# First mixture's results added inside the second attention, its weights loaded earlier, and the row buffer blanked from the payload buffer

### What is the reference?

```python
x = x + tanh(g_xattn[0]) * attention_0(ctx, layernorm(x))     # 16 heads of 64
x = x + tanh(g_ffn[0])   * mixture_0(layernorm(x))            # 8 experts, 2 a row, gelu, 512 hidden
x = x + tanh(g_xattn[1]) * attention_1(layernorm(x), ctx)     # 16 heads of 8
x = x + tanh(g_ffn[1])   * mixture_1(layernorm(x))            # 8 experts, 2 a row, silu gate, 256 hidden
return x
```

### Which lines change?

The first mixture's results are added in the set-up only for the first four groups. The other twelve are summed on GpSimd, added on VectorE, measured and given their factors within the second attention's loop, two groups in each even step, their factors finished in the odd step behind it. The second attention's weights are loaded on SyncE's queue, one in each of the first eight blocks of the first mixture, instead of on ScalarE's queue in the set-up. The row buffer is blanked from the first payload buffer, which is zeroed for it: 32 transfers of 16 rows for each partition in one piece, ahead of the first mixture's weights, instead of 64 transfers that repeat one blank row eight times, behind them. The routing's first writes to the payload and slot buffers wait for that blanking.

```diff
-BLANK_ROWS = 8
+BLANK_ROWS = 16
 class RowFactors:            # now for one or two kinds of rows, from a first chunk on
-    def __init__(self, nc, sem, rows, stats, mean, rstd, tmp):
+    def __init__(self, nc, sem, rows, stats, mean, rstd, tmp, first=0):
...
+        self.steps = 40 if kinds == 2 else 22
 # routing, where a round first writes its slots and its payload
         if exists(h - self.ring, self.ROUNDS):
             vec.wait_ge(*self.sent_before(h))
+        elif self.cleared is not None:
+            vec.wait_ge(*self.cleared)
 # attention_0
-    blank = sb("a0_blank", [P, PW])
+    routing.cleared = (blanked, 16 * BLANKS)
+    blank = routing.payload(0)[:].rearrange("p t k c -> p (t k c)")
...
-        scratch_on_sync(sp)
         sp.wait_ge(blank_ready, 1)
         for span in rows_dram.rearrange("(n p r) c -> n p (r c)", p=P, r=BLANK_ROWS):
-            sp.dma_start(span.rearrange("p (r c) -> p r c", c=PW), blank[:].unsqueeze(1).broadcast_to([P, BLANK_ROWS, PW])).then_inc(blanked, 16)
+            sp.dma_start(span, blank).then_inc(blanked, 16)
+        scratch_on_sync(sp)
...
-                    if isinstance(sending, int) and sending == 0:
-                        pool.wait_ge(blanked, 16 * BLANKS)
 # SecondWeights.on_sync, called for each block b of the first mixture
+        if 0 <= b < len(self.attention.loads):
+            self.attention.on_sync(sp, b)
 # the adding of a mixture's results, now a class whose steps are placed by its callers
+class Combine:
+    RING = 4
...
+    def load(self, sp, g):
+        if g >= self.RING:
+            sp.wait_ge(self.summed, g - self.RING + 1)
+        for k in range(2):
+            sp.dma_start(self.pairs[g % self.RING][:, k, :, :], self.kept[:, k, TT * g:TT * (g + 1), :]).then_inc(self.pairs_in[g % self.RING], 16)
+    def sum(self, pool, g):
+        pool.wait_ge(self.pairs_in[g % self.RING], 32 * (g // self.RING + 1))
+        if g >= 2:
+            pool.wait_ge(self.added, g - 1)
+        self.nc.gpsimd.tensor_tensor(self.sums[g % 2][:], self.pairs[g % self.RING][:, 0, :, :], self.pairs[g % self.RING][:, 1, :, :],
+                                     ALU.add).then_inc(self.summed, 1)
+    def add(self, vec, g):
+        vec.wait_ge(self.summed, g + 1)
+        self.nc.vector.tensor_tensor(self.tiles(g), self.sums[g % 2][:], self.tiles(g), ALU.add).then_inc(self.added, 1)
 # attention_1, set-up
+    AHEAD = 4
+    adding = Combine(nc, stack, new_sem, "m0", pairs_dram, x_sb)
+    later_factors = RowFactors(nc, sem, (x_sb,), stats, mean, rstd, tmp, first=AHEAD * TT // RowFactors.CHUNK)
...
-            for dst, src in loads:
-                act.dma_start(dst[:], src).then_inc(weights_in, 16)
             factors_scalar(act)
...
-            add_on_vector(vec)
+            for g in range(AHEAD):
+                adding.add(vec, g)
+                vec.wait_ge(adding.added, g + 1)
+                for t in range(TT * g, TT * (g + 1)):
+                    last = nc.vector.bn_stats(stats[:, t, :], x_sb[:, t, :])
+                last.then_inc(stats_written, 1)
 # attention_1, loop
+    def added_at(g):
+        return AHEAD + g if g >= 0 and g % 2 == 0 and AHEAD + g < NM else None
+    def factors_at(g):
+        c = (AHEAD + g - 1) * TT // RowFactors.CHUNK
+        return c if g >= 0 and g % 2 == 1 and c * RowFactors.CHUNK < NT else None
...
+                    if g + 2 >= AHEAD:                                    # ScalarE, before it normalises group g + 2
+                        act.wait_ge(recentred, (g + 2 - AHEAD) // 2 + 1)
...
+                if added_at(g) is not None and u in (0, 3):               # GpSimd
+                    adding.sum(pool, added_at(g) + u // 3)
+                if factors_at(g) is not None and u in (0, 1, 2):
+                    later_factors.newton(nc.gpsimd, pool, factors_at(g), False, u)
...
+                if added_at(g) is not None:                               # VectorE
+                    c = added_at(g)
+                    if u in (1, 4):
+                        adding.add(vec, c + u // 4)
+                    if u in (2, 5):
+                        vec.wait_ge(adding.added, c + u // 5 + 1)
+                        for t in range(TT):
+                            later_factors.tile_stats(vec, c * TT // RowFactors.CHUNK, TT * (u // 5) + t)
+                    if u in (6, 7):
+                        later_factors.moments(vec, c * TT // RowFactors.CHUNK, u - 6)
+                if factors_at(g) is not None and u == 4:
+                    tiles = later_factors.tiles(factors_at(g))
+                    vec.wait_ge(later_factors.chain, later_factors.at(factors_at(g), 22))
+                    nc.vector.scalar_tensor_tensor(recentre[:, tiles], mean[:, tiles], -1.0, rstd[:, tiles], ALU.mult, ALU.mult).then_inc(recentred, 1)
```

More of the change, by code:

```diff
@@ L86 @@
     CHUNK = 8
-    STEPS = 40
     GUESS = 1597463007.0
-    def __init__(self, nc, sem, rows, stats, mean, rstd, tmp):
[L91 to L94, removed]
+    def __init__(self, nc, sem, rows, stats, mean, rstd, tmp, first=0):
+        kinds = len(rows)
+        self.nc, self.rows, self.kinds, self.first = nc, rows, slice(0, kinds), first
+        self.steps = 40 if kinds == 2 else 22
+        self.stats = stats.rearrange("p (k t) s -> p k t s", k=kinds)
+        self.mean, self.rstd = (a.rearrange("p (k t) -> p k t", k=kinds) for a in (mean, rstd))
+        width = kinds * self.CHUNK
+        part = [tmp[:, 0, width * i:width * (i + 1)].rearrange("p (k t) -> p k t", k=kinds) for i in range(7)]
         self.gap, self.var, self.arg, self.root, self.minus_half, self.square, self.three_halves = part
@@ L102, in tile_stats, with at @@
         tile = self.CHUNK * c + t
-        for k in range(2):
+        for k in range(len(self.rows)):
             last = self.nc.vector.bn_stats(self.stats[:, k, tile, :], self.rows[k][:, tile, :])
         last.then_inc(self.seen, 1)
+    def at(self, c, n):
+        return self.steps * (c - self.first) + n
     def link(self, queue, c, n, instruction):
         instruction.then_inc(self.chain, 1)
-        queue.wait_ge(self.chain, self.STEPS * c + n)
+        queue.wait_ge(self.chain, self.at(c, n))
     def begin(self, vec):
@@ L117, in moments @@
         if half == 0:
-            vec.wait_ge(self.seen, self.CHUNK * (c + 1))
+            vec.wait_ge(self.seen, self.CHUNK * (c - self.first + 1))
             self.link(vec, c, 1, v.tensor_tensor(mean, m_even, m_odd, ALU.add))
@@ L141, in newton @@
         to = self.rstd[:, :, self.tiles(c)] if part == 2 and not again else root
-        queue.wait_ge(self.chain, self.STEPS * c + n)
+        queue.wait_ge(self.chain, self.at(c, n))
         self.link(queue, c, n + 1, engine.tensor_tensor(square, root, root, ALU.mult))
         self.link(queue, c, n + 2, engine.tensor_tensor(square, square, minus_half, ALU.mult))
-        if c == 0 and part == 0 and not again:
+        if c == self.first and part == 0 and not again:
             queue.wait_ge(self.const_done, 1)
@@ L459, in number @@
             pool.wait_ge(*self.sent_before(h))
+        elif self.cleared is not None:
+            pool.wait_ge(*self.cleared)
         if exists(h - 1, self.ROUNDS):
@@ L1265, in _ @@
     def _(pool):
-        nc.gpsimd.memset(blank[:], 0.0).then_inc(blank_ready, 1)
+        nc.gpsimd.memset(blank, 0.0).then_inc(blank_ready, 1)
         routing.begin_on_pool(pool)
@@ L1403, in routing_constants, with __init__, sb, on_sync @@
     return names, on_pool
+class AttentionWeights:
+    def __init__(self, nc, stack, sem, wq1, bq1, wk1, bk1, wv1, bv1, wo1, bo1):
+        def sb(name, shape):
+            return stack.enter_context(nc.sbuf_tensor("a1_" + name, shape, F32))
+        self.w_query, self.w_key, self.w_value, self.w_out = (sb(n, [P, P]) for n in ("w_query", "w_key", "w_value", "w_out"))
+        self.b_query, self.b_key, self.b_value = (sb(n, [P, 1]) for n in ("b_query", "b_key", "b_value"))
+        self.b_out = sb("b_out", [P, P])
+        self.weights_in = sem("a1_weights_in")
+        self.loads = [(self.w_query, wq1), (self.w_key, wk1), (self.w_value, wv1), (self.w_out, wo1),
+                      (self.b_query, bq1.rearrange("(p a) -> p a", a=1)), (self.b_key, bk1.rearrange("(p a) -> p a", a=1)),
+                      (self.b_value, bv1.rearrange("(p a) -> p a", a=1)),
+                      (self.b_out, bo1.rearrange("(a n) -> a n", a=1).broadcast_to([P, P]))]
+    def on_sync(self, sp, i):
+        dst, src = self.loads[i]
+        sp.dma_start(dst[:], src).then_inc(self.weights_in, 16)
 class SecondWeights:
@@ L1411, with __init__ @@
     LOAD_AT, TURN_AT = (4, 8, 12), 4
-    def __init__(self, nc, stack, new_sem, w1_1, w3_1, w2_1, gate1, ident, router):
-        self.nc, self.ident, self.router = nc, ident, router
+    def __init__(self, nc, stack, new_sem, w1_1, w3_1, w2_1, gate1, ident, router, attention):
+        self.nc, self.ident, self.router, self.attention = nc, ident, router, attention
```

(75 more changed lines are left out.)

21 lines of the change are left out of this document (11 added, 10 removed).

### What did one profiled run look like?

One profiled execution on the slowest core, in us unless ns is written; L12 is line 12 of the kernel. 1 busy time (PEld: TensorE's weight loads), 2 busy tenths in 40 slices (PEclk: granted clock), 3 DMA queues, 4 the chain that ended last, 5 costly groups with the idle time before them and its releaser, 6 DMA issues. The chain is left out here.

```text
span 2145.3 us, 46907 instructions
## 1 busy us (share of the span) xinstructions
PE 1845.6 (86%) x14121; PEld 1699.3 (79%) x14121; DVE 1443.6 (67%) x3714; ACT 1509.4 (70%) x4578; POOL 1146.9 (53%) x1426
## 2 busy tenths in 40 slices
PE   4999999999999999996199998099999999549990
PEld 3899999999999999996189998067777777449990
DVE  4688888887878777775334443657777777537762
ACT  2788888888888888885078886177677776337770
POOL 3443446555454636454535556443466666647774
PEclk7899999999999999999599999599999999669995
DMA  4999980000000000000198774500000000158877
GB/s 120 191 142 162 161 142 15 8 11 12 7 15 4 19 1 18 5 16 16 40 312 260 229 226 125 163 1 1 6 20 21 20 20 21 39 145 256 252 224 235
DMA packets 197901, 197.49 MB, mean 92 GB/s; under 512 B 17886, under 2 KB 168821, under 8 KB 197568
## 3 DMA queue, kind: packets, MB, share of 16 engines
q1 hardware_dynamic: 166272, 152.92, 30.3%
q0 software_dynamic: 17664, 33.88, 4.6%
q10 hardware_dynamic: 13760, 8.20, 1.3%
HBM read 119.68 MB, written 81.28 MB: 94 GB/s over the span
## 5 line engine op out<-in xcount | busy, mean ns | idle before, releaser
L1284 POOL TENSOR_TENSOR a_probs<-a_exps,a_rsums 128x512 f32<-128x512 f32 x256 | 266.2, 1040 | 363.3 <-DVE a_rsums L1168 329.2
L1141 ACT ACTIVATE a_exps<-a_p_scores,a_negmax 128x128 f32<-128x128 f32 x1024 | 364.7, 377 | 6.9 <-DVE a_negmax L1172 6.8
L482 POOL DMA_INDIRECT rows_dram<-a_r_payload,a_r_slots x256 | 256.7, 1003 | 80.1 <-issue 55.4
L1026 PE MATMUL a_p_scores<-a_kvT,a_queries 128*128 128x128 f32 x2048 | 270.4, 275 | 0.0
L1026 PEld LDWEIGHTS a_p_scores<-a_kvT,a_queries 128*128 128x128 f32 x2048 | 251.4, 192 | 0.0
L2139 POOL TENSOR_TENSOR a_key_heads<-a_keys,a_head_mask 128x512 f32<-128x512 f32 x128 | 132.9, 1038 | 184.4 <-PE a_p_scores L1947 171.9
L1177 DVE TENSOR_TENSOR a_probsT_lo<-a_p_probsT,a_probsT_hi 128x512 fp32r<-128x512 f32 x256 | 176.7, 690 | 65.2 <-ACT a_probsT_hi L1126 62.4
L1141 ACT ACTIVATION_READ_ACCUMULATOR a_exps<-a_p_scores,a_negmax 128x1 f32 x1024 | 220.4, 215 | 0.0
L1184 DVE TENSOR_TENSOR a_attended_lo<-a_p_attended,a_attended_hi 128x512 fp32r<-128x512 f32 x256 | 176.5, 690 | 53.6 <-ACT a_attended_hi L1133 53.0
L1706 POOL DMA_INDIRECT pairs_dram<-m0x_result,m0x_targets x142 | 143.7, 1012 | 127.3 <-ACT m0x_result L1649 78.3
L1133 ACT CAST a_attended_hi<-a_p_attended 128x512 fp32r<-128x512 f32 x256 | 151.3, 591 | 82.7 <-PE a_p_attended L985 72.0
(11 more groups left out here) (339 smaller groups left out, 5720.6 us busy)
## 6 DMA issues: line engine op xcount, KB each, us to landing
m0x_weights<-m_weights_dram SPq DMA_DIRECT2D x71, 514.0 KB
rows_dram<-a_blank SPq DMA_DIRECT2D x64, 520.0 KB
m1x_weights<-m_weights_dram SPq DMA_DIRECT2D x71, 384.0 KB, 3.6
m0x_rows<-rows_dram SPq DMA_DIRECT2D x71, 130.0 KB, 2.8
m1x_rows<-rows_dram SPq DMA_DIRECT2D x71, 130.0 KB
m0c_pairs<-pairs_dram SPq DMA_DIRECT2D x32, 256.0 KB, 3.7
m1c_pairs<-pairs_dram SPq DMA_DIRECT2D x32, 256.0 KB, 6.1
x_sb<-in_x_dram SPq DMA_DIRECT2D x8, 512.0 KB, 8.6
```

The costliest lines, as they stand in the source:

```text
L482: pool.indirect_dma_start(out=self.rows_dram, out_offset=bass.IndirectOffsetOnAxis(ap=self.slots(h)[:, t, k:k + 1], axis=0), in_=self.payl ...
L1026: last = nc.tensor.matmul(p_scores[u % 2][:, i, :], queries[:, 4 * half + i, b, :, :], kvT[j][:, b, :, :], start=True, stop=True)
L1141: last = nc.scalar.activation(exps[u % 2][:, i, :], p_scores[u % 2][:, i, :], ACT.Exp, bias=negmax[u % 2][:, i:i + 1], accum_out=sums[u % ...
L1284: nc.gpsimd.tensor_tensor(probs[us % 2][:], exps[us % 2][:], rsums[us % 2][:].unsqueeze(2).broadcast_to([P, 4, P]), ALU.mult).then_inc(pro ...
```

### How long did it take before?

| | us |
|---|---|
| median of 3 runs | 2163.63 |
| lowest to highest | 2159.13 to 2169.04 |
| the profiled execution | 2147.04 |
| its span in the profile | 2145.3 |
| TensorE (matmul) busy | 1845.6 (86%) |
| ScalarE busy | 1509.4 (70%) |
| VectorE busy | 1443.6 (67%) |
| GpSimd busy | 1146.9 (53%) |

### What did the forecast say?

The passage was taken to be on the path, ScalarE waiting until VectorE had added all sixteen groups. 28 us saved less 6 us charged in the loop gave 22 us: 2163.6 - 22 = 2142 us, range 2130 to 2158.

### What happened to the run time?

Change in run time: -0.23%.

| | kernel before, us | changed kernel, us | ratio, 95% interval |
|---|---|---|---|
| the comparison of record, 20 runs each | 2163.18 | 2157.50 (2151.78 to 2164.79) | 0.9977 (0.9969 to 0.9986) |
| on a second chip, 14 and 4 runs | 2143.67 | 2156.29 (2154.13 to 2158.06) | 1.0060 (1.0043 to 1.0077) |

The change made the kernel 5.7 us faster where the kernel before takes 2163 us, and 12.6 us slower on a chip where that takes 2144 us; the changed kernel takes the same on both. Of the 22 us that were forecast, about a quarter came on the first chip and nothing on the second. The profiled execution of the changed kernel took 2155.08 us, like its timed runs; that of the kernel before, 2147.04 us, is like the second chip's. So the two first traces are most likely not from equal chips, and their difference of 8.0 us is not the measured one.

A forecast was written before the change was run, and what follows sets the result against it.

The forecast's parts named there:

- 28 us saved in the passage from the first mixture to the second attention: Passage from first mixture to second attention: about 4 us of weight waiting and 24 us of twelve groups go, together 28.
- 6 us given back in the second attention's loop: Second attention's loop: most of 39 us moved onto VectorE hides, but delayed maxima sometimes reach TensorE; 6 us charged.
- next to nothing lost elsewhere: Outside passage and loop: weight loads in the first mixture cost 1 us or less, the new blanking waits nothing.
- VectorE's idle time at about 68 us over the twelve groups: Second attention's loop: VectorE has about 68 us idle over some 300 us, so most of the moved work hides.
- the six factor chains: Second attention's loop: six small chains of factors move onto VectorE, estimated at 2.5 us each.
- The forecast's own way to the other side: Second attention's loop: all 39 us delay it in full, 28 saved become 11 lost, 2175 us; slower by over 0.5%: 0.05.
- 4 of waiting for weights: Passage: VectorE starts weight work at 1352.32 though the first sum was ready at 1348.31; earlier loading saves about 4 us.
- 24 of twelve groups: Passage: twelve of sixteen groups leave, each an add of 1.13 and statistics of 0.87 us, saving 24 us.
- The eight weight loads at the head of the first mixture: Head of the first mixture: eight weight loads placed there cost 1 us or less.
- The blanking: Opening of the first attention: larger pieces sent before the expert weights end earlier; new waits cost nothing, nothing is gained.

### Why was the prediction wrong?

**What was forecast.** 28 us saved in the passage from the first mixture to the second attention, 6 us given back in the second attention's loop, next to nothing lost elsewhere: 2142 us. Measured: 2157.5 us, ratio to the kernel before 0.9977 (0.9969 to 0.9986): a gain of 5.7 us in place of 22, at the very end of the range of 2130 to 2158. That it lies inside is luck: what the traces explain adds up to 10 us lost, not gained, and the rest comes from a difference between chips that the forecast did not have (below). On a chip where the kernel before is quicker the change made it 12.6 us slower, 1.0060 (1.0043 to 1.0077).

**The main cause: the second attention's loop gives 28 us back, not 6.** With all adding in the loop left out, the changed kernel took 2129.5 us instead of 2157.5. The step that failed is the one that put VectorE's idle time at about 68 us over the twelve groups and concluded that most of the added work hides in it, so that 6 us are enough. That idle time was an average over unlike units; a step of the loop takes one group of 512 rows in eight of them, 0 to 7. In an even step the kernel before shows VectorE waiting 0.76 to 1.67 us for TensorE's scores before it takes their maximum, which opens a unit, up to unit 5, and not at all from unit 6 until unit 5 of the odd step behind: there its own work, routing included, is the limit. The change puts the second statistics in unit 5 and the moments (mean and variance of each row) in 6 and 7. In a later even step these units grew from 5.03, 3.42 and 3.62 us to 5.79, 4.44 and 4.51, and in each of the six even steps with added work by 2.6 to 2.9 us together, some 16 us in all. What filled the waits was nearly free: with adds and statistics alone in the loop, about 19 us of VectorE work, the kernel took 2132.2 us, 2.7 more than without any; with the moments, about 11.5 us of work, it took 2144.0 us, 11.8 more. Each of these medians stands for four or five runs that scatter by 9 to 14 us, so single differences are good to some us.

**A term that was missing: GpSimd.** The forecast put the six factor chains on VectorE alone, at an estimate of 2.5 us each that came from no row. On VectorE the traces show ten operations of moments a chain, 1.9 us; the Newton steps, an iteration for a reciprocal root, run on GpSimd. They cost the last 13.5 us (2157.5 against 2144.0 us without them). They were queued ahead of the scatters at the head of the odd steps and waited up to 7.4 us for the moments; GpSimd then ran without a gap, and small VectorE operations stalled behind it, one for 3.02 us instead of 0.17. The three odd steps that have scatters from their head rose from 25.8 to between 30.2 and 31.3 us. TensorE's mean granted clock in them was 0.91 to 0.94 instead of 1.00, but in the changed kernel's first trace VectorE waits for no scores there until the last unit, so the lower clock did not set their length up to that unit; what it costs behind them, as where it was 0.50, its lower level, from 1603 to 1609 us and a unit took 5.44 us instead of 2.81, was not separated. The Trainium skill, in "SBUF — State Buffer", section "SBUF: two separate sides", says that VectorE and GpSimd share one pair of ports under an exclusive lock that is held for a whole instruction, for which a VectorE operation with two inputs in SBUF contends with a GpSimd operation that reads SBUF, and that the loser blocks. The trace agrees as to the stall, and shows it outlasting single instructions: 3.02 us, across three of GpSimd.

**The proof that place is the cause.** With all of the same work, but the adds in units 0 and 1, the statistics in 2 and 3 and the moments in 4, and GpSimd's sums ahead of them, the kernel took 2135.6 us, 21.9 less than the changed kernel, ratio 0.9868 (0.9846 to 0.9891) to the kernel before. The move takes away both costs at once: the work beyond VectorE's waits, and GpSimd's wait for the moments. What the loop still costs there, 2135.6 - 2129.5 = 6.1 us, is about the charge that the forecast had made: it fits work that lies in the waits, and in the change as it stood about half of it did not. The forecast's own way to the other side, all the added work paid for in full and 11 us lost, came close in number to the 12.6 us lost on the second chip, but not for its reason: 12 us were lost ahead of the passage, and the same work in another place is not paid for in full.

**What was right.** The size of the passage from mixture to attention: 28 us were forecast, 4 of waiting for weights and 24 of twelve groups, and the traces of one chip show 28.4 us (52.8 to 24.4 us). The two first traces, 29.1 us apart, show the terms: 5.4 us less until the first add, 22.9 for the twelve groups, and 0.8 in the shorter chain of factors behind them.

**Two smaller terms that were mis-sized.** The eight weight loads at the head of the first mixture were forecast at 1 us or less. On one chip the start of the ninth scatter, counted from the first, moved from 15.5 to 19.0 us, and the distance stayed at 3 to 4 us until the last one. SyncE's queue in the changed kernel's trace from that chip shows why:

```profile
1079.60 0.35 SPq L1587 DMA_DIRECT2D m0x_weights<-m_weights_dram  x1
1079.99 0.43 SPq L1436 DMA_DIRECT2D a_w_query<-in_L_xattn_wq_dram  x1
1081.18 0.34 SPq L1583 DMA_DIRECT2D m0x_rows<-rows_dram  x1
```

The loads stand between a block's weights and the next block's rows; these two were 1.10 us apart before and are 1.58 us apart now, while TensorE is still waiting for its first blocks. The blanking was forecast to be free. Its transfers are off the path, but the first attention's 256-column products take 282 ns instead of 279 (medians), 5 to 6 us in all, in the stretches behind the blanking as well; with the old blanking put back, the changed kernel took 2151.5 us instead of 2156.3 on one chip, from few runs whose ranges overlap. Without the blank tile the buffers behind it lie elsewhere; that this is the reason fits, since the effect outlasts the transfers, but the runs do not part it from the rest of the blanking.

**What stays open.** The kernel before takes 2163 us on one chip and 2144 us on two others, while the changed kernel takes 2157.5 and 2156.3 us. All that the traces explain (28.4 us saved, and 2.1 in the second mixture; 28.0, 7.2 and 5.1 us paid) is the slower outcome, +10.0 us between the spans on one chip. The 18 us or so by which the change is better on the first chip lie, as the changed kernel takes the same on both, in something of the kernel before that is slower there, and there is no trace of it from that chip. Its blanking, whose last transfers were issued at 307 to 316 us in three traces, with the first scatter at 334 to 335 us, is one candidate, and the old set-up another; neither was tried. How the 28.0 us divide between VectorE's own work, GpSimd's stalls and TensorE's clock is known to some us only.

### What carries over to other kernels?

Idle time is a place, not a sum: before work is moved into a loop, read for each unit whether the engine's idle time ends on another engine, and put the work only there; units without such a wait paid about every added microsecond here (11.5 us of moments cost 11.8). Look at every engine that the moved chain touches, and do not queue an operation that waits for a late result ahead of work that is ready. Take the traces that are compared from one chip, and read the change of a stage from marks in both.

### What did the runs show of the hardware?

- A VectorE operation on 8 elements a partition, 0.17 us in other steps of the loop, took up to 3.02 us while GpSimd ran without gaps; it did not get in between GpSimd's instructions.
- VectorE's add of 128x512 took 1.13 us in the old set-up, where it ran beside GpSimd's next sum, and 0.67 to 0.71 us in that set-up's first and last group, in the new set-up and, in the mean, in the loop.
- Behind four small GpSimd operations GpSimd stood 0.80 us before an indirect transfer, in all nine cases of a trace; behind a 128x512 operation it was 0.17 us.
- A 128x256 matmul of the first attention took 282 ns or 279 ns (medians) in two kernels whose instructions for it are the same, at a granted clock of 1.00 in both; with 96 of them in a group, some 2 ns each in the mean would make the 0.21 us by which a steady group is longer.
- Blanking the same 34 MB in pieces of 8,320 bytes instead of 520, and ahead of the first mixture's weights instead of behind them, was issued from 63 to 150 us instead of from 84 to 307; the two were not tried apart.
- One and the same kernel took 2163 us on one chip and 2144 us on two others, with repeats within 0.5%; another took 2157 and 2156 us. The sign of a change of half a per cent can hang on the chip.
